# Attention over blocks of 64 keys without the zeros, six expert answers summed by TensorE and VectorE, and dispatching scatters tied to steps of the attention

**Trace summary.** How to read it: one execution, slowest core, us unless ns; L and a number is a source line. 1 busy time by engine, 2 the same in 40 slices (tenths; PEclk the granted TensorE clock), 3 DMA queues, 4 the chain that set the end, 5 groups by cost and what they waited for, 6 DMA issues and landing times.

```text
span 2009.4 us, 48031 instructions
## 1 busy us (share of the span) xinstructions
PE 1424.8 (71%) x8734; PEld 1133.0 (56%) x8735; DVE 1113.8 (55%) x5440; ACT 678.0 (34%) x2374; POOL 980.7 (49%) x1052
## 2 busy tenths in 40 slices
PE   5444445499898999304875665766469998999896
PEld 5343334377776777202654554554357776777785
DVE  5433333466565666576464544544646665666576
ACT  2111112044444444100553443443134443444310
POOL 3545554455454555682034424334545554555487
PEclk8666666699999999656987877877589999999998
DMA  8742222345454544582012212112245554455399
GB/s 298 252 159 85 85 85 82 108 149 152 141 158 144 153 150 146 173 278 67 7 57 77 79 60 84 70 67 87 105 128 154 156 156 138 149 155 150 118 313 309
DMA packets 156134, 275.36 MB, mean 137 GB/s; under 512 B 29094, under 2 KB 108475, under 8 KB 156096
## 3 DMA queue, kind: packets, MB, share of 16 engines
q1 hardware_dynamic: 112000, 157.39, 26.1%
q0 software_dynamic: 39936, 113.33, 15.6%
q10 hardware_dynamic: 4160, 4.19, 0.6%
HBM read 147.90 MB, written 135.27 MB: 141 GB/s over the span
## 4 chain that ended last, share of the span: by engine, by line
PE 36%; issue 27%; SPq 8%; another core or an unknown queue 8%; POOL 6%; DVE 5%; DMA 5%; ACT 3%; DVEq 1%; POOLq 1%; ACTq 0%
PE ps L583 29%; PE ps L684 4%; POOL xres L566 4%; DMA ans<-answers 3%; SPq L444 2%; PE ps L713 2%; DMA blk<-dispatch_rows 2%; SPq L449 2%; POOL dispatch_rows L539 1%; ACT ans L1101 1%; ACT ans L1116 1%; SPq L409 1%; SPq L414 1%; POOL answers L552 1%
## 5 line engine op out<-in xcount | busy, mean ns | idle before, releaser
L552 POOL DMA_INDIRECT answers<-yb,didx x448 | 441.1, 985 | 429.3 <-issue 249.0
L539 POOL DMA_INDIRECT dispatch_rows<-blk,idx x384 | 377.3, 983 | 550.2 <-DVE idx L1284 432.9
L583 PE MATMUL ps<-wgu,xbt 128*128 x1792 | 474.2, 387 | 10.5 <-ACT xbt L1024 3.4
L583 PEld LDWEIGHTS ps<-wgu,xbt 128*128 128x128 f32 x1792 | 307.6, 192 | 51.3 <-issue 26.5
L1413 DVE SCALAR_TENSOR_TENSOR hb<-ps,wcol,sg 128x128 f32<-128x128 f32 x448 | 157.2, 351 | 275.3 <-ACT sg L1030 166.2
L583 PE MATMUL ps<-wdn,hbt 128*128 x896 | 282.5, 397 | 33.1 <-ACT hbt L1034 21.6
L1401 DVE SCALAR_TENSOR_TENSOR picked<-iota_e,etab,blk 128x32 f32<-128x32 f32 x896 | 190.2, 250 | 53.6 <-DMA blk<-dispatch_rows 24.5
L1030 ACT ACTIVATE sg<-ps 128x128 f32<-128x128 f32 x448 | 124.6, 278 | 270.4 <-PE ps L583 179.0
L583 PEld LDWEIGHTS ps<-wdn,hbt 128*128 128x128 f32 x896 | 152.2, 189 | 99.5 <-issue 85.1
L684 PE MATMUL ps<-ident,blk 128*128 128x128 f32 x896 | 178.3, 281 | 39.5 <-DMA blk<-dispatch_rows 37.4
L1024 ACT COPY xbt<-ps 128x256 f32<-128x256 f32 x448 | 168.1, 375 | 113.2 <-PE ps L684 101.9
(11 more groups left out here) (188 smaller groups left out, 2200.1 us busy)
## 6 DMA issues: line engine op xcount, KB each, us to landing
blk<-dispatch_rows SPq DMA_DIRECT2D x448, 160.0 KB
ans<-answers SPq DMA_DIRECT2D x64, 512.0 KB, 4.4
ans<-answers SPq DMA_DIRECT2D x64, 256.0 KB, 4.2
wgu<-in_gate_up SPq DMA_DIRECT2D x32, 256.0 KB
answers<-yb,didx POOLq DMA_INDIRECT x448
dispatch_rows<-blk,idx POOLq DMA_INDIRECT x384
dispatch_rows<-padt SPq DMA_DIRECT2D x32, 160.0 KB
wdn<-in_down SPq DMA_DIRECT2D x16, 256.0 KB
```

Source lines behind the costliest of these rows:

```text
L539: pool.indirect_dma_start(out=rows_dram, out_offset=bass.IndirectOffsetOnAxis(ap=idx[:, q, k:k + 1], axis=0), in_=rows[:, q, :], in_offset ...
L552: pool.indirect_dma_start(out=answers_dram, out_offset=bass.IndirectOffsetOnAxis(ap=didx[:, q:q + 1], axis=0), in_=yb[:, q, :], in_offset= ...
L583: return nc.tensor.matmul(out_, lhs, rhs, start=start, stop=stop)
```

**Timings so far.**

| what | value |
|---|---|
| time, median of 3 runs | 1996.62 us |
| the profiled execution's own time, its span | 2011.17 us, 2009.4 us |
| busy over the span | PE 1424.8, DVE 1113.8, ACT 678.0, POOL 980.7 us |
| first combine: first load of answers to last statistics | 826.0 to 921.5 us |
| attention: first normed tile to last statistics of the routing behind it | 961.5 to 1422.8 us |
| second combine: first to last final sum | 1909.9 to 2004.2 us |
| 450 to 850 us (first experts) | PE busy 342.6 of 400, granted clock 0.96 |
| 1150 to 1250 us (attention) | PE busy 61.2, DVE 47.5, ACT 38.9, POOL 41.8 of 100, granted clock 0.77 |

**Reference program.**

```python
x = x + 0.5 * ffn(layernorm(x))      # x: [1, 4096, 256] f32
x = x + attn(layernorm(x))
x = x + 0.5 * ffn(layernorm(x))

def attn(x):                          # local attention inside segments of SEG = 64 tokens, 8 heads of 32
    local = mha(x.reshape(T // 64, 64, 256), ...)          # softmax over the 64 keys of the segment
    glob = mha(x.reshape(T // 64, 64, 256).mean(axis=1), ...)   # 4 heads of 64, over the 64 segment means
    return local + repeat(glob, 64)

def ffn(x):                           # E = 32 experts, TOP_K = 6 of them for each token, I = 128
    scores = sigmoid(x @ gate_weight.T)
    ...                               # 4 of 8 groups, then 6 experts; weights normalised, times 2.5
    routed = sum over the 6 chosen experts of weight * (silu(x @ gate.T) * (x @ up.T)) @ down.T
    shared = (silu(x @ shared_gate.T) * (x @ shared_up.T)) @ shared_down.T
    return routed + shared
```

**Patch.** Three parts. In the attention, the scores' exponentials are stored in the order `2 * r + c` of the heads, `prob` and `pt` hold 64 keys for each of 128 queries, one multiply makes the probabilities, the transposes take two heads of one segment each, v is computed with the two halves of a head group placed under each other, and the mix takes 64x64 blocks in two PSUM banks. In the first combine, TensorE adds five answers in PSUM by matmuls with the identity, and VectorE adds the sixth and the sum of five to `xres`; POOL has no part in it. In the second routing, POOL waits before each of its 12 scatters for another step of the attention.

```diff
+        def pool_route_paced(pool, s):
+            def step_of(i, k):
+                return ((a_s, i + 1), (a_o, i), (a_qk, i + 2), (a_out, i), (a_v, i + 2), (a_pt, i + 1))[k]
+            def pair(p, q0):
+                pool.wait_ge(s.slots, p + 1)
+                pool.wait_ge(s.rx, p + 1)
+                pool.sem_inc(s.take, 1)
+                for t in range(2):
+                    i = p * 2 + (6 + t)
+                    for k in range(TOPK):
+                        if exists(i):
+                            event, value = step_of(i, k)
+                            if not isinstance(value, int) or value <= NT:
+                                pool.wait_ge(event, value)
+                                pool.sem_inc(s.take, 1)
+                        q = q0 + t
+                        pool.indirect_dma_start(
+                            out=rows_dram, out_offset=bass.IndirectOffsetOnAxis(ap=idx[:, q, k:k + 1], axis=0),
+                            in_=rows[:, q, :], in_offset=None).then_inc(s.scat[q], 16)
...
+        def pe_sum(pe, s):
+            def body(i, q):
+                j = q % 2
+                pe.wait_ge(s.ans[0][j], 16 + visits(i, j, 2, 16))
+                positive(pe, s.sum, i - 3)
+                for k in range(4):
+                    m = mm(ps[:, 2 + q, 0:D], ident[:], ans[:, j, k * D:(k + 1) * D], start=(k == 0), stop=False)
+                m.then_inc(s.four, 1)
+                pe.wait_ge(s.ans[1][j], 16 + visits(i, j, 2, 16))
+                mm(ps[:, 2 + q, 0:D], ident[:], ans[:, j, 4 * D:5 * D], start=False).then_inc(s.five, 1)
...
+        def v_sum(v, st, s):
+            def own(i, j):
+                v.wait_ge(s.ans[1][j], 16 + visits(i, j, 2, 16))
+                v.tensor_tensor(xtile(i), ans[:, j, 5 * D:], xtile(i), ALU.add).then_inc(s.own, 1)
...
+            def final(i, q):
+                v.wait_ge(s.own, i + 1)
+                v.wait_ge(s.five, i + 1)
+                v.tensor_tensor(xtile(i), ps[:, 2 + q, 0:D], xtile(i), ALU.add).then_inc(s.sum, 1)
...
         def pe_v(pe, i):
             positive(pe, a_vs, i)
-            for c in range(KC):
-                m = mm(ps[:, VO, 0:D], xn2t[:, c * P:(c + 1) * P], wil[:, c, 2 * D:3 * D],
-                       start=(c == 0), stop=(c == KC - 1))
+            for g in range(2):
+                for c in range(KC):
+                    for half in range(2):
+                        m = mm(ps[half * SEG:(half + 1) * SEG, VO, V0 + g * P:V0 + (g + 1) * P],
+                               xn2t[:, c * P + g * SEG:c * P + (g + 1) * SEG],
+                               wil[:, c, 2 * D + half * P:2 * D + (half + 1) * P],
+                               start=(c == 0), stop=(c == KC - 1))
             m.then_inc(a_v, 1)
...
+            pe.sem_inc(a_passed, 1)
+            for g in range(2):
                 for r in range(4):
-                    h = 4 * c + r
-                    m = mm(ps[HDL * r:HDL * (r + 1), HD, c * P:(c + 1) * P],
-                           vv[:, j, h * HDL:(h + 1) * HDL], pt[:, h, :])
+                    for half, bank in enumerate((HD, VO)):
+                        keys, at_ = slice(half * SEG, (half + 1) * SEG), g * P + r * HDL
+                        m = mm(ps[HDL * r:HDL * (r + 1), bank, g * SEG:(g + 1) * SEG],
+                               vv[keys, j, at_:at_ + HDL], pt[keys, g * 4 + r, :])
             m.then_inc(a_o, 1)
...
-            for h in range(HL):
-                m = pe.transpose(ps[:, QK + h // 4, (h % 4) * P:(h % 4 + 1) * P], prob[:, h, :], ident[:])
+            for r in range(4):
+                for g in range(2):
+                    seg = slice(g * SEG, (g + 1) * SEG)
+                    m = pe.transpose(ps[:, QK + g, r * SEG:(r + 1) * SEG],
+                                     prob[seg, 2 * r:2 * r + 2, :].rearrange("p h k -> p (h k)"), ident[seg, seg])
             m.then_inc(a_pt, 1)
...
-            act.copy(pt, ps[:, QK:QK + 2, :].rearrange("p b (h q) -> p (b h) q", h=4)).then_inc(a_pts, 1)
+            act.copy(pt.rearrange("p (g r) q -> p g (r q)", g=2), ps[:, QK:QK + 2, 0:4 * SEG]).then_inc(a_pts, 1)
...
-            for g in range(2):
-                rows_ = slice(g * SEG, (g + 1) * SEG)
-                m = v.tensor_tensor(prob[rows_, :, rows_], ssub[rows_, :, :],
-                                    rden[rows_, :].unsqueeze(2).to_broadcast([SEG, HL, SEG]), ALU.mult)
-            m.then_inc(a_pr, 1)
+            v.tensor_tensor(prob[:], ssub, rden[:].unsqueeze(2).to_broadcast([P, HL, SEG]),
+                            ALU.mult).then_inc(a_pr, 1)
...
             pool_experts(pool, X[0])
-            pool_combine(pool, C[0], False)
-            pool_route(pool, R[1])
+            pool_route_paced(pool, R[1])
```

More of the change, by code:

```diff
@@ L244, in build @@
         ssub = share(HL, SEG)
-        pt = share(HL, P)
+        pt = share(HL, SEG)
         osb = share(D)
@@ L253, in build @@
         psum_ = sb("psum_", [P, HL])
-        prob = sb("prob", [P, HL, P])
+        prob = sb("prob", [P, HL, SEG])
         rden = sb("rden", [P, HL])
@@ L336, in __init__ @@
                 self.out = s("cb_out")
+        class SumSems:
+            def __init__(self):
+                s = lambda name: sem(f"{name}_0")
+                self.ans = [[s(f"cs_ans{part}_{j}") for j in range(2)] for part in range(2)]
+                self.four = s("cs_four")
+                self.five = s("cs_five")
+                self.own = s("cs_own")
+                self.sum = s("cs_sum")
         R = [RouteSems(n) for n in range(2)]
         X = [ExpertSems(n) for n in range(2)]
-        C = [CombineSems(n) for n in range(2)]
+        C0, C1 = SumSems(), CombineSems(1)
         m_xn = sem("mean_xn")
@@ L349, in build @@
         a_xn = sem("at_xn")
+        a_passed = sem("at_passed")
         a_xt = sem("at_xt")
@@ L452, in sp_experts, with sp_sum, load_answers, sp_combine @@
                 body(g, False)
-        def sp_combine(sp, x, s, r, last):
-            if last:
+        def sp_sum(sp, x, s):
+            ans_v = answers_dram.rearrange("(n p k) d -> n p (k d)", p=P, k=TOPK)
+            def load_answers(i, j):
+                positive(sp, s.four, i - 1)
+                sp.dma_start(ans[:, j, 0:4 * D], ans_v[bass.ds(i, 1)][:, :, 0:4 * D].rearrange("a p d -> (a p) d")
+                             ).then_inc(s.ans[0][j], 16)
+                positive(sp, s.five, i - 1)
+                positive(sp, s.own, i - 1)
+                sp.dma_start(ans[:, j, 4 * D:], ans_v[bass.ds(i, 1)][:, :, 4 * D:].rearrange("a p d -> (a p) d")
+                             ).then_inc(s.ans[1][j], 16)
+            for q in range(4):
+                sp.wait_ge(x.scat[q], 16 * (NB // 4))
+            for i in range(2):
+                load_answers(i, i)
+            with sp.Fori(1, NT // 2) as pair:
                 for j in range(2):
-                    sp.wait_ge(r.store[j], 16 * (NT // 2))
+                    load_answers(pair * 2 + j, j)
+        def sp_combine(sp, x, s, r):
+            for j in range(2):
+                sp.wait_ge(r.store[j], 16 * (NT // 2))
             ans_v = answers_dram.rearrange("(n p k) d -> n p (k d)", p=P, k=TOPK)
@@ L475, in sp_combine @@
             sp.wait_ge(x.pick, 2 * NB)
-            if last:
-                for q in range(4):
-                    load_tokens(q, q)
+            for q in range(4):
+                load_tokens(q, q)
             for q in range(4):
@@ L487, in sp_combine @@
                     i = g * 4 + (q + 4)
-                    if last:
-                        sp.wait_ge(s.gu, i - 3)
-                        load_tokens(i, q)
+                    sp.wait_ge(s.gu, i - 3)
+                    load_tokens(i, q)
                     load_answers(i - 2, q % 2)
@@ L505, in make_consts @@
             st.did(pool.memset(padt[:, COL_DEST:ROW], float(NOWHERE)))
-            st.did(pool.memset(prob[:], 0.0))
             st.did(pool.memset(seg_mean[:], 0.0))
@@ L544, in pool_route @@
                 body(g, 2)
+        def pool_route_paced(pool, s):
[17 more added lines that the diff above has]
+                            in_=rows[:, q, :], in_offset=None).then_inc(s.scat[q], 16)
+            with pool.Fori(0, 6) as g:
+                pair(g * 2, 0)
+                pair(g * 2 + 1, 2)
+            for p in range(12, NT // 2):
+                pair(p, 2 * (p % 2))
         def pool_experts(pool, s):
@@ L555, in pool_experts, with pool_combine @@
                         oob_is_err=False).then_inc(s.scat[q], 16)
-        def pool_combine(pool, s, last):
+        def pool_combine(pool, s):
             def body(i, j):
@@ L577, in build @@
         T2, OUT = 0, HD
+        V0 = D
         RK_ATTEND = 1
@@ L762, in pe_combine @@
             down(NT - 1, 3)
+        def pe_sum(pe, s):
[8 more added lines that the diff above has]
+                mm(ps[:, 2 + q, 0:D], ident[:], ans[:, j, 4 * D:5 * D], start=False).then_inc(s.five, 1)
+            for i in range(4):
```

(103 more changed lines are left out.)

**Outcome.** The kernel now needs 5.6% less time.

The changed kernel took 1889.24 us (median of 10 runs, 1869.44 to 1898.25), the kernel before 1996.53 us (10 runs, 1983.74 to 2007.19). The ratio is 0.9441, with a 95% interval of 0.9399 to 0.9482: faster, by 107 us of the medians.

The account below looks back on a forecast made before the run. No engine was taken to bound the attention, 461 of 1997 us, but a stall during POOL's 12 back-to-back scatters. The terms summed as 1997 - 88 - 15 - 3 = about 1890 us, range 1845 to 1955.

Parts of the forecast that it names:

- the tied scatters: In the attention: tying each scatter to a step breaks POOL's burst; pair about 21 to 23 us, 80 to 95 less.
- the attention without zeros: In the attention: one multiply of 0.69 us goes per tile, the copy of 1.01 us halves; some 15 us less.
- the first combine: In the first combine: TensorE takes over POOL's three adds (mean near 0.88 us); 3 us gained at most, or lost.
- clock term: In the attention: the clock that the stall costs adds perhaps 15 us to the stall's about 113 us.
- The strongest case against: In the attention: scatters per stretch, not back-to-back issue, make the stall; pair 30 us, time 2015 us; slower 0.10.

**Why the prediction was right, and where it wasn't.**

The forecast was 1890 us, in a range of 1845 to 1955 us, from three terms: the tied scatters 88 us, the attention without zeros 15, the first combine 3. The time was 1889 us. One term was right in mechanism and carries all of the gain; the other two, 18 us together, brought nothing. That the sum meets the time to 1 us is luck: the right term was 16 us too small, and that made up for the two that failed.

**The main cause.** In the kernel before, POOL issued the 12 scatters of a pair of tiles 1.28 us apart, and some 6 us into each burst PE, ACT and DVE nearly stopped for 11 us, in each pair that has scatters. In the changed kernel each scatter waits for a step of the attention, which puts them 1.86 us apart on average, with halts. The attention went from 461.3 to 357.3 us. With only the tied scatters added to the kernel before, it took 0.949 of its time (1893.7 us; 0.9378 to 0.9601); with only the tie taken out of the changed kernel it took 0.9997 (0.9958 to 1.0035), and the attention 461.8 us. What the tie changes is the rate: with scatters tied to nothing but held 2.10 us apart the attention took 369.2 us, without a stall. What in the scatters stops PE stays open.

**The tied scatters, forecast at 80 to 95 us less and a pair of 21 to 23 us.** Right in mechanism, and nearly in size: the pair takes 22.3 us (357.3 / 16), and the attention is 104 us shorter. The 88 us of the sum are about 16 too low, and lower than their own pair: 21 to 23 us against 28.8 would give 93 to 125 us over 16 pairs. The mean of 28.8 us takes in the first pairs, where nothing is scattered yet; a pair with scatters took 31.0 us (a burst of 15.3 us and 15.67 us of POOL waiting for the next) and takes 22.2 us now (108 scatters in 200 us). The forecast read 7 scatters in the 11.4 us of the stall; the trace has 8, the burst of 15.3 us is the same. Its clock term, perhaps 15 us that the stall costs through a lower clock, can't be told apart from the stall itself: with only the tie added, PE's busy time for the same 2957 passes of the attention fell from 314.5 to 290.6 us, at a granted clock of 0.87 against 0.79.

**The attention without zeros, forecast at 15 us less, with a part of its gain given back by more and smaller matmuls for v and the mix.** This step failed: no gain can be told from zero, and the passes aren't what took it. Tied, the attention takes 357.3 us without zeros (353.6 in a second profile, on another chip) and 358.2 with them; untied, 461.8 and 461.3. The chain did get shorter: one multiply of 0.692 us for two of 0.686, a copy of 0.587 for one of 1.012. In 200 us of the tied kernels (1080 to 1280) PE's transposes, busy and idle time together, went from 39.1 to 12.0 us. In the same 200 us the mix went from 23.5 to 41.5 us, of which 17.8 is waiting for issue, and the q/k matmuls, whose code is unchanged, from 49.1 to 55.6 us: 111.7 against 109.1 us for the three.

The number of passes (3854 in the attention, 2957 before) doesn't explain it. The v matmuls are busy as long as before (35.2 against 36.3 us in the attention), and the new mix is the cheaper one where no stall falls on it. These are the same 1024 passes of the mix in the whole attention, first in the changed kernel, then in the changed kernel with its scatters back to back (busy, mean ns of one, idle time ahead and its releasers):

```profile
L640 PE MATMUL ps<-ans,vv 64*32 64x64 f32 x1024 | 33.8, 243 | 31.3 <-issue 26.1 <-ACT ans L1191 4.6
L640 PE MATMUL ps<-ans,vv 64*32 64x64 f32 x1024 | 18.1, 262 | 6.3 <-ACT ans L1191 4.7 <-issue 1.3
```

With the tied scatters and the zeros kept the mix was busy 27.6 us. By these rows, what took the gain is what is left of the stall: in the changed kernel it falls on the mix, and the q/k matmuls right behind it run at half the clock (16 passes in 2.05 us at a granted clock of 1.00 around 1112 us, 14 in 3.35 us at 0.50 around 1123 us, behind a stall). In the whole attention PE waited 36.3 us for issue without the zeros, 7.4 of it once at the end, and 14.3 us with them. With the scatters untied and 2.10 us apart PE was busy 267.8 us for this attention, in the changed kernel 297.9. Why the rest of the stall is longer without the zeros, whether because more passes meet it or because it comes at another point, no run shows.

**The first combine on TensorE, forecast at 3 us gained or lost.** Counted as a gain, it is a loss: from the first load of answers to the attention it took 138.7 to 142.8 us in seven profiles with TensorE's sum and 135.5 to 137.8 in three with POOL's, some 4 us more. The forecast was right that the adds of POOL set the pace (two of 0.88 us and one of 0.75 us a tile) and that PE would hold the buffers longer: the next load waited 55.0 us in all for PE's matmuls (30 times), where it had waited 38.8 us for DVE's first sum (29 times). Now the loads set the pace: DVE waited 37.0 us for them in 28 tiles. They ran at 262 GB/s in the mean before (833 to 922 us), not at some 280 as the forecast had it, and at 257 GB/s now.

**The strongest case against,** a stall that comes from how many scatters lie in a stretch and not from their being back to back, with a time of 2015 us, was half right. The rate is what matters: untied scatters 1.41 us apart left the attention at 457.0 us, and 2.10 us apart it took 369.2 us without a stall. It didn't come to pass because the tie itself lowers the rate: POOL halts 1.4 to 2.0 us for PE after two to four scatters, and the stall that was looked at in the changed kernel ended after some 4 us, in such a halt, where it had lasted 11 us.

**What to carry to other kernels.**

- When several engines idle at once and the releaser named is "issue" or "remote", look for what another engine was doing back to back at that time, and how long it had been at it; here shares of busy time from 35% (POOL) to 68% (PE) hid a stall of over a third of each round.
- Spread software-issued scatters over the work beside them. Waits on steps of that work did it at less cost than the one other way compared on the same chip: a fixed filler ended the stall too, but at 2.10 us the kernel took 45 us more than with the tie (in the profiles 15.6 us more in the attention and 35.5 behind it, with scatters left over).
- Splitting matmuls to leave out zeros doesn't always leave out columns: of the parts of this attention only the transposes have half the columns; the mix has as many as before in twice the passes, v twice as many. PE's busy time rose, from 290.6 us with zeros to 297.9 without, tied.
- Before a missing gain is put down to smaller matmuls, look at the same matmuls in a kernel where no stall falls on them: the mix was busy 33.8 us in the changed kernel and 18.1 us with the scatters back to back, where the stall falls on other matmuls.

**What the runs showed of the hardware that was not expected.**

**A burst of scatters delays PE's signals and PE itself, with 256 B a row as with 1280 B.** With each row of the scatters cut to 64 of 320 columns the attention took 460.8 us, as long as before. In the kernel before, the transposes of one tile ended at 1210.61 us, by the modelled end. ACT's copy of them began ten microseconds later, with only a short copy ahead of it (start, duration, idle time ahead):

```profile
1211.91 0.37 ACT L1095 COPY ans<-ps 128x256 f32<-128x256 f32 x1 [1.77 <-remote]
1220.50 1.01 ACT L1101 COPY ans<-ps 128x1024 f32<-128x1024 f32 x1 [8.21 <-remote]
```

Meanwhile PE ran one pass of 32x64 in 0.7 to 1.4 us where 32 had taken 0.49 us:

```profile
1202.34 0.49 PE L583 MATMUL ps<-ans 32*64 32x64 f32 x32
1209.52 1.09 PE L917 MATMUL ps<-ident,prob 128*128 128x128 f32 x8 [0.89 <-DVE prob L1597]
1216.21 0.35 PE L583 MATMUL ps<-ans 32*64 32x64 f32 x1 [1.10 <-issue]
1217.62 0.26 PE L583 MATMUL ps<-ans 32*64 32x64 f32 x1 [1.06 <-issue]
```

The first of these passes began at 1212.43 us, behind the transposes, so it isn't the transposes' start that is late; whether their end or its signal is, the modelled ends can't tell. From 1210 to 1222 us the only DMA queue with packets was the scatters' own:

```profile
q0 software_dynamic: 432, 1.48, 33.3%
```

So no queue that loads instructions moved anything in this stall. The Trainium skill, Runtime: NRT & Kernel Launch, section "Instruction fetch mechanics", says that engines refill their instruction memory in blocks by DMA and that a branch outside the window stalls; by that rule a stall of that kind would have packets of the instruction queues in it, and this one has none. What in the issuing of scatters blocks PE was not found. What the runs bound is the rate: scatters of 128 rows 1.28 and 1.41 us apart stalled it after a few, 2.10 and 2.51 us apart left no such stall in their two profiles; in the second experts of the changed kernel they come 1.84 us apart on average (211 in 389 us), and PE is busy 367.5 of those 389 us.

**The part behind the attention is shorter in the kernels with the new attention and sum,** 572.7 to 578.0 us in four profiles (without the kernels with fixed distances of 2 us and more, and without the quicker chip), against 584.1 to 586.6 us in three without, though its code is the same. It more than offsets the 4 us lost in the first combine. It isn't the tie, which is on both sides (572.7 us with it and 573.9 without, in the new attention and sum; 584.1 and 586.6 in the old). The cause is open.

**Chips differ.** The same kernel before took 1942 us on one chip and 1990 to 2000 us on the others, half of what this change brings. Only ratios within one chip are to be compared.
